# Attention output of a linear-attention block: one float32 product, or three float32r passes on high and low parts

### Which function is being tuned?

```python
h = _layernorm(x, axis=-1) * (1 + ca) + sa
x = x + ga * attn(h)
h = _layernorm(x, axis=-1) * (1 + cb) + sb
x = x + gb * ffn(h)

# attn(h)
q = feature_map(h @ Wq + bq)      # elu + 1, split in heads
k = feature_map(h @ Wk + bk)
v = h @ Wv + bv
kv = einsum('bhnd,bhne->bhde', k, v)
out = einsum('bhnd,bhde->bhne', q, kv) / (einsum('bhnd,bhd->bhn', q, k.sum(axis=2)) + EPS)[..., None]
return out @ Wo + bo
```

### What was edited?

`qT` becomes `qT_hi` (float32r, still written by ScalarE) and `qT_lo`, which VectorE computes as the PSUM bank minus `qT_hi`. `qT_lo` shares its memory with `hT_lo`, the low part of the transposed input of the projections. The gated matrix becomes `mg_hi` and `mg_lo`: the gating is computed twice, rounded and in full, and the difference taken. Each float32 product of the attention output becomes three float32r passes.

```diff
-        qT = sb("qT", [P, DC, N])
+        qT_hi = sb("qT_hi", [P, DC, N], F32R)
...
+        qT_lo = hT_lo
...
-                act.activation(qT[:, ch, :], banks[ch][:, :], ACT.Copy).then_inc(qT_s, 1)
+                act.activation(qT_hi[:, ch, :], banks[ch][:, :], ACT.Copy).then_inc(qT_hi_s, 1)
...
-                dve.tensor_tensor(mg[:, :].rearrange("p (h n) -> p h n", h=DC),
+                dve.tensor_tensor(mg_hi[:, :].rearrange("p (h n) -> p h n", h=DC),
                                   KV[:, :].rearrange("p (h n) -> p h n", h=DC),
-                                  ga_b[:, :].unsqueeze(1).broadcast_to([P, DC, D]), ALU.mult).then_inc(mg_s, 1)
+                                  ga_b[:, :].unsqueeze(1).broadcast_to([P, DC, D]), ALU.mult).then_inc(m_hi_s, 1)
+                dve.tensor_tensor(m_full.rearrange("p (h n) -> p h n", h=DC),
+                                  KV[:, :].rearrange("p (h n) -> p h n", h=DC),
+                                  ga_b[:, :].unsqueeze(1).broadcast_to([P, DC, D]), ALU.mult).then_inc(m_full_s, 1)
+                dve.wait_ge(m_hi_s, b + 1)
+                dve.wait_ge(m_full_s, b + 1)
+                dve.tensor_tensor(mg_lo[:, :], m_full, mg_hi[:, :].bitcast(F32), ALU.subtract).then_inc(mg_s, 1)
+
+            def qT_low(J, ch, banks=Q):
+
+                dve.wait_ge(qT_hi_s, 2 * J + ch + 1)
+                dve.tensor_tensor(qT_lo[:, ch, :], banks[ch][:, :], qT_hi[:, ch, :].bitcast(F32),
+                                  ALU.subtract).then_inc(qT_lo_s, 1)
...
+                    qT_low(0, 0, U)
+                    qT_low(0, 1, U)
                     add_x(0, 0, 0, 0, Y)
...
                     if f == 0 and g == 1 and not is_last(b):
                         gate_m(b + 1)
+                    if f == 1 + late and do_b:
+                        if do_kv:
+                            dve.wait_ge(v_mm, 2 * H)
+                        qT_low(J, 0)
+                        qT_low(J, 1)
                     if not (first and f == 0):
                         add_sine(c - 1, (f - 1) % FC)
...
-                    pe.wait_ge(qT_s, 2 * J + 2)
+                    pe.wait_ge(qT_lo_s, 2 * J + 2)
...
-                        last = pe.matmul(o[:, t * D:(t + 1) * D], qT[:, k, sl], mg[:, k * D:(k + 1) * D],
-                                         start=False, stop=t == 1 and k == DC - 1)
+                        last = passes(o[:, t * D:(t + 1) * D], (qT_hi[:, k, sl], qT_lo[:, k, sl]),
+                                      (mg_hi[:, k * D:(k + 1) * D], mg_lo[:, k * D:(k + 1) * D]),
+                                      False, t == 1 and k == DC - 1)
```

More of the change, by code:

```diff
@@ L107, in adaln_block @@
         kvm = sb("kvm", [P, DC, P])
-        kvx = sb("kvx", [P, DC, P])
-        ksr = sb("ksr", [P, DC, P])
+        kv_work = sb("kv_work", [P, 2, DC, P])
+        kvx, ksr = kv_work[:, 0, :, :], kv_work[:, 1, :, :]
+        m_full = kv_work[:, :, :, :].rearrange("p a h e -> p (a h e)")
         kvT_ks = sb("kvT_ks", [P, 2 * D])
-        mg = sb("mg", [P, 2 * D])
+        mg_hi, mg_lo = sb("mg_hi", [P, 2 * D], F32R), sb("mg_lo", [P, 2 * D], F32R)
         qp = sb("qp", [P, TPG, D])
@@ L193, in adaln_block @@
         q_mul, n_sum, n_eps, n_rec, q_sc = (sem(n) for n in ("q_mul", "n_sum", "n_eps", "n_rec", "q_sc"))
-        tr_q, qT_s, o_mm, x1_s = (sem(n) for n in ("tr_q", "qT_s", "o_mm", "x1_s"))
+        tr_q, qT_hi_s, qT_lo_s, o_mm, x1_s = (sem(n) for n in ("tr_q", "qT_hi_s", "qT_lo_s", "o_mm", "x1_s"))
+        m_hi_s, m_full_s = sem("m_hi_s"), sem("m_full_s")
         curb_s, stat_b, aggr_b, ve_b_s, rs_b_s, xn_b_s = (
@@ L1246, in _ @@
                     m_products(0)
-            pe.wait_ge(qT_s, 2)
+            pe.wait_ge(qT_lo_s, 2)
             transpose_h(0, U)
```

### What did one profiled run look like?

How to read it: one execution, slowest core, us unless ns; L and a number is a source line. 1 busy time by engine, 2 the same in 40 slices (tenths; PEclk the granted TensorE clock), 3 DMA queues, 4 the chain that set the end, 5 groups by cost and what they waited for, 6 DMA issues and landing times.

```text
span 778.2 us, 12866 instructions
## 1 busy us (share of the span) xinstructions
PE 709.8 (91%) x4267; PEld 622.1 (80%) x4267; DVE 600.5 (77%) x1232; ACT 432.6 (56%) x682; POOL 354.7 (46%) x455
## 2 busy tenths in 40 slices
PE   6998848999989999999989999999989999899895
PEld 4576737898878888888879888888879888788785
DVE  3864867878797888878797887879698876968774
ACT  1423437485756566475756656575745756456463
POOL 3043424445454635456354654546444544645342
PEclk9979989999999999999999999999999999999998
DMA  5350000010020002000020001000000000000000
GB/s 192 114 184 0 14 0 1 1 41 2 6 84 15 28 0 88 0 13 27 0 88 13 27 0 53 34 13 27 1 35 15 28 1 35 0 29 1 35 28 27
DMA packets 9913, 25.33 MB, mean 33 GB/s; under 512 B 1026, under 2 KB 6222, under 8 KB 8852
## 3 DMA queue, kind: packets, MB, share of 16 engines
q1 hardware_dynamic: 9740, 24.81, 8.9%
q10 hardware_dynamic: 136, 0.05, 0.0%
HBM read 16.38 MB, written 8.48 MB: 32 GB/s over the span
## 4 chain that ended last, share of the span: by engine, by line
PE 51%; DVE 24%; issue 10%; ACT 8%; POOL 4%; DMA 1%; DVEq 1%; POOLq 0%; SPq 0%; ACTq 0%
PE U L1030 5%; PE U L1032 5%; PE U L1031 5%; PE Y L1030 4%; PE Q L1030 4%; PE Y L1031 4%; PE Y L1032 4%; PE Q L1031 3%; PE Q L1032 3%; DVE wk L866 3%; DVE xn_b L852 3%; DVE a_lo L878 3%; ACT er L512 3%; DVE st_b L841 2%; ACT L512 2%
## 5 line engine op out<-in xcount | busy, mean ns | idle before, releaser
L1030 PE MATMUL Y<-w_hi,a_hi 128*128 128x256 f32 x512 | 149.6, 292 | 2.4 <-DVE a_lo L878 2.4
L1031 PE MATMUL Y<-w_lo,a_hi 128*128 128x256 f32 x512 | 144.7, 283 | 0.0
L1032 PE MATMUL Y<-w_hi,a_lo 128*128 128x256 f32 x512 | 144.6, 282 | 0.0
L552 ACT ACTIVATE nt<-U,cur_f 128x512 int32<-128x512 f32 x128 | 88.0, 687 | 97.8 <-PE U L1032 96.1
L878 DVE SCALAR_TENSOR_TENSOR a_lo<-wk,a_hi 128x512 fp32r<-128x512 f32 x128 | 108.7, 849 | 29.3 <-ACT a_hi L566 29.3
L417 POOL TENSOR_SCALAR wk<-wk,cur_f 128x512 f32<-128x512 f32 x128 | 91.0, 712 | 87.4 <-DVE wk L872 87.3
L872 DVE SCALAR_TENSOR_TENSOR wk<-wk,gcoef,U 128x512 f32<-128x512 f32 x128 | 94.1, 735 | 40.9 <-ACT wk L558 40.8
L1030 PE MATMUL U<-h_hi,w_hi 128*128 128x512 f32 x256 | 109.6, 428 | 3.4 <-DVE h_lo L858 1.9
L866 DVE SCALAR_TENSOR_TENSOR wk<-U,nt 128x512 f32<-128x512 f32 x128 | 87.9, 687 | 26.6 <-ACT nt L552 25.0
L1030 PEld LDWEIGHTS Y<-w_hi,a_hi 128*128 128x128 f32 x512 | 97.1, 190 | 7.5 <-DVE a_lo L878 3.4
L1032 PE MATMUL U<-h_hi,w_lo 128*128 128x512 f32 x256 | 102.0, 398 | 0.0
(11 more groups left out here) (188 smaller groups left out, 1530.6 us busy)
## 6 DMA issues: line engine op xcount, KB each, us to landing
xr<-in_L_attn_x SPq DMA_DIRECT2D x8, 1024.0 KB, 4.8
out<-xr SPq DMA_DIRECT2D x16, 512.0 KB, 2.6
stage<-in_L_ffn_W SPq DMA_DIRECT2D x2, 1024.0 KB, 5.5
q_ring<-in_L_wmod SPq DMA_DIRECT2D x1, 1536.0 KB, 6.6
ga_b<-full_rows SPq DMA_DIRECT2D x8, 128.0 KB, 2.7
bv_b<-full_rows SPq DMA_DIRECT2D x8, 128.0 KB, 3.0
gb_b<-full_rows SPq DMA_DIRECT2D x8, 128.0 KB, 2.9
stage<-in_L_attn_Wq SPq DMA_DIRECT2D x1, 256.0 KB, 9.2
```

Of the source, the lines that this page charges most:

```text
L552: act.activation(turns_i[:, f % 2, :], U[f % 2][:, :], ACT.Identity, scale=0.1 / TURN, bias=cur_f[:, g, f:f + 1]).then_inc(kr_s, 1)
L1030: pe.matmul(out, a[0], b[0], start=first, stop=False)
L1031: pe.matmul(out, a[0], b[1], start=False, stop=False)
L1032: return pe.matmul(out, a[1], b[0], start=False, stop=last)
```

### How fast was the old version?

| | before |
|---|---|
| time, median of 3 runs | 782.41 us (781.18 to 782.59) |
| the profiled execution's own time | 780.0 us |
| its span | 778.2 us |
| TensorE busy (matmul) | 709.8 us, 91% |
| VectorE busy | 600.5 us, 77% |
| ScalarE busy | 432.6 us, 56% |
| GpSimd busy | 354.7 us, 46% |
| share of the chain that ended last | TensorE 51%, VectorE 24%, issue 10%, ScalarE 8%, GpSimd 4% |
| mean granted TensorE clock | 0.98 |
| `gate_m`, L813, VectorE | 8 operations, median 681 ns |

### What was predicted before the run?

TensorE was taken as busy 91% of the span, but waiting mid-window for VectorE's normalised rows. The sum, 0 - (little of 9) + 2 + 1 less a remainder of 1 to 2, gave about 1.6 us more: 784.0 us, range 777 to 792.

### Faster or slower?

Run time went up by 0.61%.

| | before | after |
|---|---|---|
| time, median of 16 runs each | 779.35 us (777.35 to 782.59) | 785.09 us (782.51 to 787.47) |
| ratio, 95% interval | | 1.0061 (1.0047 to 1.0076) |
| span of the profiled execution | 778.2 us | 783.9 us |
| TensorE busy | 709.8 us, 91% | 706.5 us, 90% |
| VectorE busy | 600.5 us, 77% | 630.5 us, 80% |

The kernel became slower by 0.6%, 4.8 us by the ratio, whose interval is 3.7 to 5.9 us; the two medians lie 5.7 us apart. VectorE gained 30 us of work and TensorE lost 3 us, but neither number is the loss.

What follows compares the result with a forecast made beforehand.

Steps and rivals of the forecast that it cites:

- TensorE's gain is off the path: Attention output products in the windows: 0.29 us freed per pair, 9 us in all, nearly all becoming longer waiting for normalised rows.
- VectorE's subtractions fit into its idle time: Two subtractions per window after the copies of transposed q, 1.4 us, mostly in idle time, next two operations 0.7 us later.
- The longer gating costs 0.3 us in each of 7 windows: Gating in every other window, 1.4 us longer: up products and attention output may start 0.3 us late, 2 us in all.
- a remainder of 1 to 2 us: Amount of 1 to 2 us taken off the sum of the forecast's terms, its place in the kernel not given.
- The lead-in costs about 1 us: two subtractions less the faster products: Lead-in, with no neighbour to hide the added work: about 1 us for the two subtractions less the faster products.

### Why was the prediction right in direction and too small?

The main cause of the outcome: the change adds two VectorE operations to the gating in the lead-in, where they stand on the chain that everything behind waits for. They hold back the q products by 2.0 us, TensorE then waits 4.29 us instead of 2.34 for the transposes, its granted clock falls to 0.50, and the attention output of group 0 is computed at 1.2 GHz. Together the first normalised rows come 4.4 us later (26.19 us behind ScalarE's copy of `kvT_ks`, a mark in the lead-in, instead of 21.77), and the kernel takes 785.09 us instead of 779.35, ratio 1.0061. With only the lead-in put back to float32 the ratio is 1.000 (0.9986 to 1.0013); the kernel before with only those two operations added has 1.0063 (1.0046 to 1.0080).

- *TensorE's gain is off the path.* Right. A pair of row tiles takes 1.41 us instead of 1.73 in a window, 0.32 us, close to the 0.29 forecast. With one pass in place of three TensorE did 5.9 us less in two batches, which took 177.40 us against 177.47. The prediction put the freed time into a longer wait for the normalised rows; that wait stayed at 5.8 us in four windows, and a wait for VectorE to empty the output banks appeared instead, 1.9 us. The kind of wait was wrong, the consequence right. Only the two stretches behind the last gating, each from one emptying of the output banks to the next, show the gain, 0.6 and 0.7 us (31.4 us instead of 31.9 and 29.7 instead of 30.4, in traces without a fall of the clock there).
- *VectorE's subtractions fit into its idle time.* Right. The added 7.1 us in two batches cost 0.23 us; in a kernel that leaves the low parts out two batches take 177.35 us, against 177.47 with them.
- *The longer gating costs 0.3 us in each of 7 windows.* Wrong in place, near in size. In the loop it costs about nothing. At the last gating, where TensorE has neither projections nor k^T v left, its wait for VectorE grows from 0.91 to 2.78 us, and the stretch around it from one emptying of the output banks to the next from 33.8 to 35.2 us; the two stretches behind give 1.3 us back, about what the prediction took off at the end as a remainder of 1 to 2 us.
- *The lead-in costs about 1 us: two subtractions less the faster products.* This is the step that failed; it costs 4.4 us. It left out the two extra operations of the gating, which stand on the path there in full: 2.0 us, 1.30 of them one subtraction that takes 0.69 in the loop. And it priced the products by 0.12 us a pass, the spacing of a busy TensorE. At the lower clock they start 0.21 us apart. Filling TensorE's wait with useless products brought the clock back to 1.00 and 2.2 us with it (781.61 us, ratio 1.0028). At full clock the two things that the prediction did count come to 0.2 us and not to 1: the subtractions cost 0.8 us there, and the faster products give 0.6 back.

By the sum of single traces: 4.4 us in the lead-in, 0.2 to 0.6 us from there to the normalised rows of the last window with projections (519.5 and 519.7 us in the two kernels with the windows of before; 519.9 and 520.1 with three passes), about 0 behind it. That meets the measured 4.8, but in part by luck: it sets a trace of the kernel before whose clock stayed at 1.00 in the lead-in against a trace in which it fell, and how often it falls in the other executions of either kernel is not known. In the profile of the changed kernel another 1.5 us lie between 215 and 262 us, where the clock fell once, near 231 us. The kernel before has such falls too, at other places, and in the one with the lead-in put back the time is that of before, so nothing puts this one down to the change.

The time itself, 785.09 us, lies near the 784.0 forecast, but in part by luck: the forecast started from a median of 782.41 us in three runs, and sixteen give 779.35. The forecast difference was 1.6 us, the measured one 4.8. The direction was met in part by luck too. Of the two terms that made the forecast slower, the 2 us of the gatings in the loop all but fell away, and the 1 us in the lead-in was counted for operations that cost 0.2; what makes the kernel slower, the gating in the lead-in and the clock, was in neither. A smaller slip bears on nothing: a window takes 44.3 us on average in the middle of the loop, not about 42.

### What carries over to other kernels?

Operations added to a helper that runs both in a pipelined loop and in the lead-in are to be priced twice. In the loop look at the idle time beside them; in the lead-in take them in full, and add what a longer wait does to TensorE's clock. In a kernel where TensorE is 91% busy its work can still be free: remove some of it in a trial and see whether the period moves. The same trial is due for the other engine: here neither 5.9 us less of TensorE nor 7.3 us less of VectorE in two batches moved the period by more than 0.12 us. What does set it was not tested.

### What was not expected of the hardware?

- Whether the clock falls behind a wait of TensorE is not decided by the length of the wait alone. Four kernels had the same work in the lead-in up to the transposes of q, and waits of 2.32 to 2.36 us for them. In two of the traces (the kernel before, and the changed one with its lead-in put back to float32) the clock stayed at 1.00. In the two others (the same lead-in, with one pass in the windows, and with no low parts in the windows) it fell to 0.50, and the first normalised rows came 24.5 us behind ScalarE's copy of `kvT_ks` instead of 21.8. The transposes of q in the second and in the third of these kernels:

```profile
86.51 1.09 PE L1143 MATMUL U<-ident,qp 128*128 128x128 f32 x8 [2.32 <-DVE qp L245]
```
```profile
86.45 1.97 PE L1143 MATMUL U<-ident,qp 128*128 128x128 f32 x8 [2.35 <-DVE qp L245]
```

In the two kernels with 4.3 us of waiting the clock fell in both traces; with the wait filled by products it stayed. The Trainium skill ("TensorE: Matmul & The Clock Gate", Part 1) calls the window in which activity is counted "free-running", which fits an outcome that differs between traces of the same work. So 2.2 us with the passes, and 2.7 us with the float32 products, are the price of one fall and not a constant of the kernel. The medians suggest that the longer wait pays it more often; with one trace of each kernel that is not shown.
- The same subtraction of 512 columns, both inputs in SBUF, took 1.30 us in the lead-in and 0.69 in the loop. In the lead-in GpSimd was at work on products of two SBUF tensors from 80.04 us on, half a microsecond before the subtraction, in the loop it was idle. The Trainium skill ("SBUF — State Buffer", "Who interferes with whom") says that VectorE with two SBUF inputs and GpSimd contend for a shared port pair; the traces agree. Two kernels with the same instructions there bear it out: the same subtraction took 1.10 us where GpSimd had begun a product 0.37 us before it, and 0.69 where GpSimd began 0.5 us after it. No run took GpSimd's work away.
- A single float32 product of 256 columns is recorded as two entries 0.216 us apart, 0.43 us in all at full clock; three float32r passes take 0.35 us (1.41 us for twelve). Three passes are cheaper on TensorE than one float32 product, by a fifth.
